# Stacking q and k by transfers instead of placing products in a four-block transformer sequence

## What was changed

`place`, `put` and the eight copies `stacked` of a round are gone. q and k columns of the weights are rearranged once per block in DRAM (14 transfers), so that pairs of heads 3k, 3k+1, 3k+2 (counted in steps of three) lie in one by-feature result; the split halves go to one tile `qk`, and 18 transfers from SyncE's queue copy its rows into one tile `stack`. All three by-feature groups of the next unit are computed in the round ahead, with their copies and subtractions. The scores of successive pairs follow one another, and the first two chunks of `fc1` come together. In the experts' loop the first matrix runs one chunk further ahead of the second.

```diff
+        def arrange_qkv(eng, l):
+            for of, to in ((qkv_w[l], qkv_dram[l, 0:C, :]), (row(qkv_b[l]), qkv_dram[l, C:C + 1, :])):
+                of_pairs, to_pairs = [ap[:, 0:2 * C].rearrange("r (g x c) -> r g x c", g=2, c=2 * D) for ap in (of, to)]
+                for j in range(3):
+                    n = len(range(3 * j, min(3 * j + 3, HP)))
+                    for g in range(2):
+                        eng.dma_start(to_pairs[:, g, j::3, :], of_pairs[:, g, 3 * j:3 * j + n, :]).then_inc(qkv_out[l], 16)
+                eng.dma_start(to[:, 2 * C:3 * C], of[:, 2 * C:3 * C]).then_inc(qkv_out[l], 16)
...
-            def put(u, k):
-                kind = 0 if k < 4 else 2
-                empty(pe, ring(u, f"qk{2 * k // 3 // 2}"))
-                empty(pe, ring(u, f"qk{(2 * k + 1) // 3 // 2}"))
-                d = fill(u, f"pl{k}")
-                for m in range(2):
...
-                    for part, c in ((qk_hi, kind), (qk_lo, kind + 1)):
-                        last = mm(d.t[:, m * S:(m + 1) * S], lhsT=place[0:rows, j, c, :],
-                                  rhs=part[0:rows, grp // 2 % 2, grp % 2 * S:(grp % 2 + 1) * S], start=(c == kind), stop=(c != kind))
...
             def scores(u, p):
-                if p % 2 == 0:
-                    for k in (p // 2, 4 + p // 2):
-                        empty(pe, ring(u, f"pl{k}"))
+                if p % 3 == 0:
+                    pe.wait_ge(stack_in[p // 3], 16 * 6 * (u + 1))
...
                 if t is not None:
-                    put(t, 0)
-                    put(t, 4)
                     scores(t, 0)
                     scores(t, 1)
                     beside(r, 0)
-                    put(t, 1)
-                    put(t, 5)
                     scores(t, 2)
-                    put(t, 2)
-                    by_feature(t, 2)
                     scores(t, 3)
                     beside(r, 1)
                 if m is not None:
                     ln_transposes(m, 1)
                 if t is not None:
-                    put(t, 6)
-                    put(t, 3)
                     scores(t, 4)
-                    put(t, 7)
                     scores(t, 5)
                 if m is not None:
                     if m >= 2 * NB:
                         gate(m)
                     layer_fc1(m, 0)
+                    layer_fc1(m, 1)
                 if t is not None:
                     scores(t, 6)
-                if mlp:
-                    layer_fc1(m, 1)
-                if t is not None:
                     scores(t, 7)
...
                 if n is not None:
                     by_feature(n, 1)
+                    by_feature(n, 2)
                     values(n)
...
             def load_qkv(l):
-                load_with_bias("qkv", wqkv_raw, wqkv_c_raw, qkv_w[l], qkv_b[l])
+                sp.wait_ge(qkv_out[l], 16 * N_QKV_PARTS)
+                load_with_bias("qkv", wqkv_raw, wqkv_c_raw, qkv_dram[l, 0:C, :], qkv_dram[l, C, :])
+
+            def stack_heads(u):
+                for k in range(3):
+                    empty(sp, ring(u, f"qk{k}"))
+                for i in range(3):
+                    n = len(range(3 * i, min(3 * i + 3, HP)))
+                    for hd in range(2):
+                        first = D * (2 * i + hd)
+                        for part, kinds in enumerate((slice(0, 3, 2), slice(0, 4, 3), slice(1, 3, 1))):
+                            to = BROW * hd + D * part
+                            sp.dma_start(f32(stack[to:to + D, :, 3 * i:3 * i + n, :]),
+                                         f32(qk[first:first + D, kinds, 0:n, :])).then_inc(stack_in[i], 16)
...
                 if r in (3, NB + 3):
                     arrange_qkv(sp, r // NB + 1)
...
+                if n is not None:
+                    stack_heads(n)
...
# GpSimd: the tile place is gone; the row of ones of k is written once
+            nc.gpsimd.tensor_copy(stack[0:BROW + HR + 1, 1, :, :].rearrange("r p s -> r (p s)"),
+                                  k_row[0:BROW + HR + 1, 0:1].broadcast_to([BROW + HR + 1, HP * S])).then_inc(k_ones, 1)
...
# ScalarE, with the copies stacked(t, 0..7) gone from the round
+            arrange_qkv(act, 0)
...
                 if n is not None:
                     qk_high(n, 0)
                     qk_high(n, 1)
+                    qk_high(n, 2)
...
# VectorE
-                    low(t, 2)
...
                     low(n, 1)
+                    low(n, 2)
                     copy_v(n)
...
# experts' loop, TensorE; ScalarE's gelu of chunk k waits for chunk k + 1 of fc1, the last for fc2
-                        fc1(mix_key(i + 1), k, ...)
+                    i2, k2 = (i + 1, k + 1) if k < 4 else (i + 2, 0)
+                    if i2 < len(MIX):
+                        mix_fc1(i2, k2)
```

More of the change, by code:

```diff
@@ L44 @@
 MAX_SQ = 16
+N_QKV_PARTS = 2 * 7
 N_EARLY_CONSTS = 9
-N_POOL_CONSTS = 37
+N_POOL_CONSTS = 24
 ROT_LAG = 14
@@ L174, in cond_seq @@
         h_buffers(1)
-        place = sb("place", [QK_ROWS, 3, 4, P], F32R)
         set_at = top[0]
@@ L183, in cond_seq @@
         area_at = top[0]
-        stack_q = sb("stack_q", [P, HP, S], F32R)
-        stack_k = sb("stack_k", [P, HP, S], F32R)
+        stack = sb("stack", [P, 2, HP, S], F32R)
         pT_at = top[0]
@@ L188, in cond_seq @@
         stage_at = top[0]
-        qk_hi = sb("qk_hi", [QK_ROWS, 2, 2 * S], F32R)
-        qk_lo = sb("qk_lo", [QK_ROWS, 2, 2 * S], F32R)
+        qk = sb("qk", [QK_ROWS, 4, 3, S], F32R)
         o_at = top[0]
@@ L307, in cond_seq @@
         gate_dram = nc.dram_tensor("gate_rows", [NL, NB, 2, C], F32, kind="Internal").ap()
+        qkv_dram = nc.dram_tensor("qkv_columns", [NL, C + 1, 3 * C], F32, kind="Internal").ap()
         rot_dram = nc.dram_tensor("rot_entries", [NB, NV], F32, kind="Internal").ap()
@@ L316, in cond_seq @@
         pin_in = sem("pin_in")
+        qkv_out = [sem(f"qkv{l}_out") for l in range(NL)]
         wg_in = sem("wg_in")
@@ L356, in cond_seq @@
         shift_in = sem("shift_in")
+        k_ones = sem("k_ones")
+        stack_in = [sem(f"stack{i}_in") for i in range(3)]
         pv_done = sem("pv_done")
@@ L400, in mix_key, with qk_rows @@
             return ("mix",) + MIX[i] if i else NU - 1
+        def qk_rows(k):
+            return 2 * D * len(range(k, HP, 3))
         def steps_at(r, i):
@@ L634, in ln_transposes @@
                 last.then_inc(d.filled, 1)
-            def put(u, k):
-                kind = 0 if k < 4 else 2
-                empty(pe, ring(u, f"qk{2 * k // 3 // 2}"))
-                empty(pe, ring(u, f"qk{(2 * k + 1) // 3 // 2}"))
-                d = fill(u, f"pl{k}")
-                for m in range(2):
-                    pair = 2 * k + m
-                    grp, j = pair // 3, pair % 3
-                    rows = QK_ROWS if pair < 15 else 2 * D
-                    for part, c in ((qk_hi, kind), (qk_lo, kind + 1)):
-                        last = mm(d.t[:, m * S:(m + 1) * S], lhsT=place[0:rows, j, c, :],
-                                  rhs=part[0:rows, grp // 2 % 2, grp % 2 * S:(grp % 2 + 1) * S], start=(c == kind), stop=(c != kind))
-                last.then_inc(d.filled, 1)
             def h_of(w):
@@ L659, in by_feature @@
                 d = fill(u, f"qk{k}")
+                rows = qk_rows(k)
                 for g in range(2):
-                    a_ = (2 * k + g) * QK_ROWS
-                    b_ = a_ + QK_ROWS
-                    last = split_mm(d.t[0:b_ - a_, g * S:(g + 1) * S], weight(wqkv_hi, wqkv_lo, wqkv_c, a_, b_), h_of(0))
+                    a_ = C * g + k * QK_ROWS
+                    last = split_mm(d.t[0:rows, g * S:(g + 1) * S], weight(wqkv_hi, wqkv_lo, wqkv_c, a_, a_ + rows), h_of(0))
                 last.then_inc(d.filled, 1)
@@ L681, in scores @@
                         lo = BROW * hd
-                        ins = mm(ds[hd].t[:, j * S:(j + 1) * S], lhsT=stack_q[lo:lo + HR, p, j * P:(j + 1) * P],
-                                 rhs=stack_k[lo:lo + HR, p, :], start=True, stop=True)
+                        ins = mm(ds[hd].t[:, j * S:(j + 1) * S], lhsT=stack[lo:lo + HR, 0, p, j * P:(j + 1) * P],
+                                 rhs=stack[lo:lo + HR, 1, p, :], start=True, stop=True)
                         if j == TT - 1:
@@ L700, in scores_T @@
                         lo = BROW * hd
-                        ins = mm(ds[hd].t[:, j * S:(j + 1) * S], lhsT=stack_k[lo:lo + HR + 1, p, j * P:(j + 1) * P],
-                                 rhs=stack_q[lo:lo + HR + 1, p, :], start=True, stop=True)
+                        ins = mm(ds[hd].t[:, j * S:(j + 1) * S], lhsT=stack[lo:lo + HR + 1, 1, p, j * P:(j + 1) * P],
+                                 rhs=stack[lo:lo + HR + 1, 0, p, :], start=True, stop=True)
                         if j == TT - 1:
@@ L926, in _, with mix_fc1 @@
                     project(t)
+            def mix_fc1(i, k):
+                e, b = MIX[i]
+                ws = sets[e % 2]
+                tok = slice(S * b, S * (b + 1))
```

(41 more changed lines are left out.)

## What the kernel has to compute

```python
B, L, C = (8, 256, 288); H = 16; D = C // H            # 16 heads of 18 features
h = _modulate(_layernorm(x), shift_msa, scale_msa)
qkv = (h @ W_qkv + b_qkv).reshape(b, l, 3, H, D)
scores = jnp.einsum('blhd,bmhd->bhlm', q * scale, k)
attn = jax.nn.softmax(scores, axis=-1)
o = jnp.einsum('bhlm,bmhd->blhd', attn, v).reshape(b, l, c)
x = x + gate_msa * (o @ W_proj + b_proj)
h = _modulate(_layernorm(x), shift_mlp, scale_mlp)
x = x + gate_mlp * (gelu(h @ W_fc1 + b_fc1) @ W_fc2 + b_fc2)
# third block: top 2 of 4 experts by a gate, each expert with its own w1, w2
```

## Where the time went without the edit

| | |
|---|---|
| time, median of 3 (lowest to highest) | 1948.45 us (1946.4 to 1952.27) |
| profiled execution, its own time | 1945.5 us |
| its span | 1943.7 us |
| TensorE busy | 1696.0 us (87%) |
| VectorE busy | 1048.0 us (54%) |
| ScalarE busy | 868.6 us (45%) |
| mean granted TensorE clock | 0.947 of full speed |
| chain that ended last | PE 58%, DVE 20%, ACT 11%, issue 8% |
| DMA | 58.99 MB, mean 30 GB/s |

### One profiled run, no edit

The page is one execution under the profiler, slowest core; times in us unless marked ns, Lnnn a source line. Parts: engine busy times, 40 slices in busy tenths (PEclk is TensorE's granted clock), DMA queues, the critical chain, the costliest instruction groups (busy, mean ns, idle before and its releaser), DMA issues.

```text
span 1943.7 us, 35013 instructions
## 1 busy us (share of the span) xinstructions
PE 1696.0 (87%) x14072; PEld 1444.6 (74%) x14072; DVE 1048.0 (54%) x2215; ACT 868.6 (45%) x1692; POOL 295.4 (15%) x673
## 2 busy tenths in 40 slices
PE   5988888888887888889898989999988799999998
PEld 4746666667666767677777778777777699999998
DVE  2256766667566765566556666655556542242222
ACT  1155455554455445444545653444554443343332
POOL 2032333334443343000000000000000000000000
PEclk9688999999999898899999988999999799999999
DMA  9200000000001100000000110000001430200001
GB/s 238 82 2 9 8 7 8 2 8 7 30 4 48 35 8 2 7 7 7 8 29 12 51 38 20 20 12 12 19 20 54 137 84 10 71 10 10 16 28 31
DMA packets 40877, 58.99 MB, mean 30 GB/s; under 512 B 5000, under 2 KB 34595, under 8 KB 40720
## 3 DMA queue, kind: packets, MB, share of 16 engines
q1 hardware_dynamic: 40720, 56.77, 10.6%
HBM read 48.88 MB, written 7.48 MB: 29 GB/s over the span
## 4 chain that ended last, share of the span: by engine, by line
PE 58%; DVE 20%; ACT 11%; issue 8%; POOL 1%; DMA 1%; POOLq 0%; SPq 0%; DVEq 0%; ACTq 0%
PE bank L443 19%; PE bank L771 13%; PE bank L745 4%; PE bank L647 4%; ACT pT L1376 4%; DVE mx L1753 3%; PE bank L462 3%; PE bank L682 3%; PE bank L716 2%; DVE g_lo L1802 2%; ACT g_hi L1390 2%; DVE inv L1759 2%; PE bank L430 2%; ACT gf L1390 2%; PE bank L701 2%
## 5 line engine op out<-in xcount | busy, mean ns | idle before, releaser
L1802 DVE TENSOR_TENSOR g_lo<-gf,g_hi 128x512 fp32r<-128x512 f32 (+1 forms) x240 | 155.5, 658 | 340.7 <-ACT gf L1390 340.6
L1390 ACT ACTIVATE g_hi<-bank 128x512 fp32r<-128x512 f32 (+1 forms) x240 | 133.7, 557 | 372.3 <-PE bank L443 371.0
L1753 DVE TENSOR_REDUCE mx<-bank 128x2 f32<-128x512 f32 x384 | 243.8, 680 | 36.0 <-PE bank L682 36.0
L1376 ACT ACTIVATE pT<-bank 128x512 f32<-128x512 f32 x384 | 197.5, 618 | 47.1 <-PE bank L701 46.5
L1141 POOL TENSOR_TENSOR rstd<-var_eps,mhalf 128x2 f32<-128x2 f32 x48 | 37.8, 788 | 933.2 <-DVE var_eps L1711 933.2
L771 PE MATMUL bank<-w_hi,g_hi 128*128 128x288 f32 x576 | 173.7, 302 | 0.0
L771 PE MATMUL bank<-w_lo,g_hi 128*128 128x288 f32 x576 | 173.7, 302 | 0.0
L771 PE MATMUL bank<-w_hi,g_lo 128*128 128x288 f32 x576 | 173.1, 301 | 0.0
L1359 ACT ACTIVATE stack_q<-bank 119x512 fp32r<-119x512 f32 x96 | 57.3, 597 | 257.5 <-PE bank L647 257.3
L682 PE MATMUL bank<-stack_k,stack_q 54*128 54x256 f32 x768 | 101.5, 334 | 55.1 <-ACT stack_q L1359 36.9
L443 PE MATMUL bank<-h_hi,w_hi 128*128 128x256 f32 x432 | 137.9, 319 | 0.0
(11 more groups left out here) (319 smaller groups left out, 4696.9 us busy)
## 6 DMA issues: line engine op xcount, KB each, us to landing
gates<-gate_rows SPq DMA_DIRECT2D x72, 144.0 KB, 3.3
w_raw<-in_L_cond_w SPq DMA_DIRECT2D x3, 1296.0 KB
w_raw<-in_L_cond_w SPq DMA_DIRECT2D x3, 1152.0 KB
x_raw<-in_L_cond_w SPq DMA_DIRECT2D x2, 1296.0 KB
x<-in_x SPq DMA_DIRECT2D x1, 2304.0 KB, 17.2
x_raw<-in_L_cond_w SPq DMA_DIRECT2D x2, 1152.0 KB
out_x<-x SPq DMA_DIRECT2D x8, 288.0 KB, 2.4
wrot<-in_L_cond_W SPq DMA_DIRECT2D x1, 2268.0 KB
```

The lines of the kernel that those rows point to most:

```text
L1376: nc.scalar.activation(pT[:, g % 2, h % HG, :], d.t[:, :], ACT.Exp, scale=SCALE).then_inc(d.drained, 1)
L1390: last = nc.scalar.activation(dst[:, 2 * k:2 * k + n, :].rearrange("p m s -> p (m s)"), d.t[:, 0:n * S], ACT.Gelu_apprx_tanh)
L1753: v.tensor_reduce(mx[:, hd, p, :], d.t[:, :].rearrange("p (j s) -> p j s", j=TT), AX.X, ALU.max, negate=True)\
L1802: v.tensor_tensor(lo, f, f32(hi), ALU.subtract).then_inc(g_ready, 1)
```

## Measured

New time over old: 0.9932, so faster.

The changed kernel takes 1937.05 us (median of 8, 1928.69 to 1944.59), the kernel before on the same chip 1949.97 us (median of 8). The ratio is 0.9932, 95% interval 0.9910 to 0.9953: faster by 13 us. The forecast was 1,928 us.

What follows compares the result with a forecast made beforehand. TensorE is busiest, but the prediction took a relay at each round's start, then paced by VectorE, as the bound: 2.9 us saved, 1.4 given back, 36 us over 24 rounds, less about 15 at the start: 1,928 us, range 1,888 to 1,968.

Steps and rivals of the forecast that it cites:

- put down as worth nothing: Experts' loop: the reordering meets a TensorE already 90% busy, so it gains nothing.
- a gain of 36 us less 15 us at the start: Rounds: net 1.5 us saved in each of 24, 36 us; against it about 15 us on the program's opening.
- VectorE would set the opening: Start of a round: eight maxima (5.4 us), some 4 us of other VectorE work and transposes put the first chunk at 10.7 us.
- the opening saves 2.9 us a round: Start of a round: the first chunk starts about 10.7 us in, where the chain had spent 13.6 us; 2.9 us saved.
- The moved by-feature group: End of a round: one by-feature group of 14, 1.9 us at full clock, goes before the projection and gives about 1.4 us back.
- The 18 transfers: The stack's transfers: 0.47 us of issue each, 8.4 us; 1.7 MB in 13 us; first six land roughly as the next scores begin.
- Rearranging the columns: Program start: q and k columns rearranged in DRAM in 144-byte runs before the first load, about 15 us, an estimate.
- The rival for the slower side: Round starts: transfers of 18 partitions slower than x's load, 3 us waiting each; with the opening about 1,985 us; slower 0.24.

## Review

### Why the prediction was right, and where it was wrong

The change made the kernel 13 us faster (1949.97 to 1937.05 us), 20 us had been forecast, and the measured time lies in the range. That it came so near is luck: two large terms were wrong and cancelled. For the rounds, with the start of the program, 21 us of gain had been summed and 10 us of loss were measured; for the experts' loop nothing had been summed and 20 us of gain were measured.

**Main cause of the outcome: the experts' loop.** It had been put down as worth nothing, because TensorE looked 90% busy there. But the idle rest was one wait per step that could be filled. Before the change TensorE waited 0.9 us in each of 24 steps, 21.5 us in all, for VectorE to free the bank of the previous result; issuing the first matrix one chunk further ahead fills the gap. With this edit alone the kernel took 1927.95 us against 1947.54 us, 20 us less, and TensorE's busy share in the loop went from 94.7% to 99.6%.

**The rounds: a gain of 36 us less 15 us at the start, forecast; a loss of 10 us measured** (1957.11 us against 1947.54 us with the experts' loop left as it was). The opening of a round is here the stretch from the end of the projection to the transpose of the maxima, and the means are those of rounds 1 to 22 of one execution each. Step by step:

- *VectorE would set the opening, and the first chunk of fc1 would start 10.7 us into the round.* Right in kind, and in size for the short rounds only: 10.2 us in round 13, where eight maxima and the other unit's normalisation and split fill VectorE as summed, but 13.2 us on average and 10.7 us or less in four rounds of 22.
- *So the opening saves 2.9 us a round.* This step failed, in two parts. The sum started from one round of the kernel before, in which the first chunk started after 13.6 us; the granted clock had fallen to 0.80 and 0.63 in that round, and three of its four neighbours (rounds 12, 13 and 15) took 12.1 us. From before to after, the first chunk starts 15.3 and 13.2 us into the opening on average: 2.1 us saved. Then 1.1 us are lost behind that point, so that the whole opening saves 1.0 us (517.6 to 495.2 us over the 22 rounds). The sum took each product at its price at full clock. With the placing and by-feature products gone, TensorE has little to do while VectorE takes maxima: in round 13 it works 0.56 of 3 us, the granted clock falls to 0.50 (1.2 of 2.4 GHz), and the 28 products of the first two chunks of fc1 take 4.9 to 6.3 us in the different rounds, not 3.6. The clock of the openings went from 0.92 to 0.71. Products of no use put into the waits brought it back to 0.94, the 28 products to 3.8 us on average, the saving to 2.7 us a round, and the kernel from 1937 to 1908.36 us, with the first chunk starting no earlier (13.2 us). So about two thirds of the opening's gain, and 24 to 29 us of the kernel, went to the clock. The Trainium skill, page "TensorE: Matmul & The Clock Gate", section "Part 1: The HAM clock gate", has it that the slow state is the default and activity releases it; the run with the products of no use agrees.
- *The moved by-feature group gives 1.4 us back at the end of the round.* Right: 1.37 us (262.7 to 292.9 us over 22 rounds).
- *Not in the sum: the factorisation.* In the first eleven rounds a reflection, a step of the QR factorisation, waits for GpSimd and VectorE in the opening, and in the one such round looked at (round 3) the chain runs through it, before the change and after. In rounds 1 to 7 the first chunk therefore starts only 0.5 us sooner than before on average (15.4 to 14.9 us), in rounds 12 to 22 2.4 us sooner (14.0 to 11.6 us). The products removed had covered part of TensorE's wait for the reflections, which rose from 26.6 to 64.6 us, and six of the seven openings of rounds 1 to 7 are longer than before (22.0 to 24.8 us before, 23.6 to 25.6 after). With the products of no use they take 20.5 to 24.0 us, so it is the clock that makes them longer than before; that the reflection keeps their gain small is read from that one chain.
- *The 18 transfers are issued in 8.4 us and moved in 13 us; the first six land as the next scores begin.* The landing was right: the first scores start at most 0.3 us after the projection's end. Issuing was mis-sized, 15.1 us for 18, and the second six came 3.4 us late in round 13 (2.7 to 4.0 us in rounds 11 to 22). That wait is mostly not on the chain, as VectorE still has maxima to take; at four of the 23 openings it is. It is also part of the idle time in which the clock falls. What it costs by itself was not isolated. The Trainium skill, page "DMA: Bandwidth & Descriptors", section "Why a DMA increments its semaphore by 16 and not by 1", says that a transfer is shared out over the largest number of engines up to 16 that divides its outer size; for 18 rows that is, by this rule, 9 of 16. The traces agree so far: while the stack's transfers moved in round 13, from 967 to 980 us, the DMA engines were busy 0.41 to 0.52 on average, and the rate was 110 to 136 GB/s. Another shape was not tried.
- *Rearranging the columns costs 15 us at the start.* This step failed. ScalarE's copy of the first qkv weights starts at 33.10 us instead of 32.45. The rearranging does lie on the chain there, but it runs beside the conditioning products, which took until 32 us before, and is done hardly later than they. The program's first reciprocal, 1.7 us earlier than before, says nothing on this: it came at 133.3 and 138.7 us in two kernels that are alike up to it.

Even with the clock back, the rounds were worth 20 us and not 36 (1908.36 us against 1927.95 us with the edit of the experts' loop alone). The opening then saves 2.7 us and the moved group takes 1.4 us, as summed; some 8 us are lost between the transpose of the maxima and the next reciprocal (526.3 us before, 534.8 us with the products of no use, over 22 rounds), which the sum left out and no run explains.

**The rival for the slower side** was transfers too slow for the start of each round, 3 us each. With one queue they were not; from two queues, where the first six landed 0.6 to 2.0 us after the projection's end, the kernel went to 1956.53 us. Its price had a slip: 3 us in 24 rounds on top of the forecast's other terms is about 2,000 us, not 1,985, which leaves the 15 us of the start out.

### What to carry to other kernels

A busy share of 90 or 95% in a steady loop is an invitation to look at the one wait per step: ask which bank or buffer the first product of a step needs and what could be issued ahead of it. Taking work off TensorE where another engine sets the pace can cost more than it saves, as the granted clock falls and the next dense block pays half as much again (28 products 5.5 us on average, 3.8 us with the clock kept up); price a product at either clock, and before removing work from an engine that waits for another, see how idle it will be. Work that was in the wrong place may have been keeping the clock up. And take a sum per round from several rounds: the one chosen here was 1.5 us longer than its neighbours.

### What the runs showed of the hardware that was not expected

- 1,088 added products made the kernel 24 to 29 us faster (1937.05 to 1908.36 us), by holding the granted clock of the openings at 0.94 instead of 0.71. Their data were zeros and ones.
- The same opening can find the clock at either level: with the same edit of the rounds the 28 products of round 3 took 3.61 us in one execution and 6.11 us in another.
- 18 transfers of 72 to 108 KB between rows of the same memory took about 0.84 us each to issue back to back, against 0.47 us for three of 108 KB from DRAM. With two queues at once nine took 10.8 us on each, and nothing landed sooner.
- 14 transfers within DRAM in runs of 144 bytes took ScalarE's queue 22 us (3 to 25 us) at the program's start, and held up the next step by 0.65 us only (32.45 to 33.10 us), as the conditioning products beside it had taken about as long.
